# Second attention: probabilities turned in 32x32 blocks on VectorE and placed by transfers within SBUF

### What is the reference?

```python
x = x + L0_attn(layernorm(x))      # 16 heads of 8, causal
x = x + L0_ffn(layernorm(x))       # a fixed linear map
x = x + L1_attn(layernorm(x))      # the stage that is changed
x = x + L1_ffn(layernorm(x))       # 64 experts, 6 of them taken

# L1_attn: q, k, v = h @ Wq, split(h @ Wkv), in 16 heads of 64
scores = einsum("bid,bjd->bij", q, k) * 64 ** -0.5
probs = softmax(scores, axis=2)
out = einsum("bij,bjd->bid", probs, v)     # heads side by side
return out @ Wo + bo
```

### Which lines change?

The attention of the second layer becomes a function of its own, unrolled over all 256 units. TensorE's eight turns of a unit and the two evacuations of them go. Instead VectorE turns each 32x32 block of the probabilities from SBUF to SBUF, 128x1024 elements in one instruction. After every four units (a quad, 2.10 MB) SyncE issues 16 transfers of 128 KB each, in pieces of 512 bytes, that carry the blocks from each band of 32 partitions to each other band. There are two buffers of turned blocks and three of placed quads. The freed PSUM holds a third slot of scores. The order of queries within a block is permuted by the transfers, and the q projection and the spread of the inverse sums write their columns in that order. The v projection becomes three products of split parts in place of one product in float32, and ScalarE in place of VectorE takes its result. Buffers that only the first layer needs are released before the second attention.

```diff
...
-            def transpose(u, at):
-                pe.wait_ge(probs_ready, at(U) + u + 1)
-                n1, n = first_half(u), key_tiles(u)
-                for half, tiles in enumerate((range(n1), range(n1, n))):
-                    if not tiles:
-                        continue
-                    wait(pe, *((evac_act, at(UA) + act_evacs[u]) if half else (evac_dve, at(U) + u)))
-                    for k in tiles:
-                        last = nc.tensor.transpose(probsT_ps[:, half, k - tiles[0], :],
-                                                   probs[:, u % PROBS, k * P:(k + 1) * P], T["ident"][:])
-                    last.then_inc(halves_ready[half], 1)
...
-            def evacuate(u, at):
-                qb, h, t = units[u]
-                if u == UB:
-                    p.wait_parts_stored(dve)
-                dve.wait_ge(halves_ready[0], at(U) + u + 1)
-                n1 = first_half(u)
-                nc.vector.tensor_copy(probsT[place(qb) % 2][:, h, 0:n1, t * P:(t + 1) * P],
-                                      probsT_ps[:, 0, 0:n1, :]).then_inc(evac_dve, 1)
...
-            def evacuate(u, at):
-                qb, h, t = units[u]
-                n1, n = first_half(u), key_tiles(u)
-                if u == UB:
-                    p.wait_parts_stored(act)
-                if n > 1:
-                    act.wait_ge(halves_ready[1], at(UA) + act_evacs[u] + 1)
-                    nc.scalar.activation(probsT[place(qb) % 2][:, h, n1:n, t * P:(t + 1) * P],
-                                         probsT_ps[:, 1, 0:n - n1, :], ACT.Copy).then_inc(evac_act, 1)
...
+class FullPlan:
+    STEPS = L1_PASSES * BATCH
+    PER_STEP = QB * L1_PER * TPB
+    UNITS = STEPS * PER_STEP
+    PER_BLOCK = L1_PER * TPB
+    BLOCKS = UNITS // PER_BLOCK
+    SLOTS, PROBS, TURNED, RING = 3, 2, 2, 3
+    PIECES, QK = 6, 4
+    PIECE_AT = [2, 4, 6, 10, 12, 14]
+    VALUES_AT = [[], [], [], [0, 1], [2], [3, 4], [5], [6, 7]]
+    MIX_AT, SPREAD_AT = 1, 0
+    LOAD_AT, SPLIT_AT = 7, 8
...
+        turned = sb("turned", [P, plan.TURNED, KT, 4, TPB, 32])
+        probsT = sb("probsT", [P, plan.RING, KT, HALF])
...
+            def copy_keys(s, half):
+                columns = slice(half * HALF, (half + 1) * HALF)
+                sp.wait_ge(qk_taken, plan.QK * s + 2 * half + 2)
+                for h, rows in enumerate(HALVES):
+                    for part in (k_hi, k_lo):
+                        sp.dma_start(part[HALVES[1 - h], s % BATCH, h, columns].bitcast(F32),
+                                     part[rows, s % BATCH, h, columns].bitcast(F32)).then_inc(keys_in, 16)
+            def place_quad(m):
+                sp.wait_ge(turned_ready, QUAD * (m + 1))
+                if m >= plan.RING:
+                    sp.wait_ge(values_done, (m - plan.RING) // L1_PER + 1)
+                for a, from_band in enumerate(BANDS):
+                    for c, to_band in enumerate(BANDS):
+                        sp.dma_start(probsT[to_band, m % plan.RING, :, a * P:(a + 1) * P],
+                                     turned[from_band, m % plan.TURNED, :, c].rearrange("p k t i -> p k (t i)")
+                                     ).then_inc(quad_in[m % plan.RING], 16)
...
+            def score(u):
+                s, qb, h, t = plan.unit(u)
+                if u % plan.PER_STEP == 0:
+                    pe.wait_ge(qk_taken, plan.QK * (s + 1))
+                    pe.wait_ge(keys_in, COPIES * (s + 1))
+                wait(pe, probs_ready, u - plan.SLOTS + 1)
+                rows = q[:, s % BATCH, h, (qb * TPB + t) * P:(qb * TPB + t + 1) * P]
+                for c in range(0, SEQ, HALF):
+                    out = scores[:, u % plan.SLOTS, c:c + HALF]
+                    nc.tensor.matmul(out, rows, k_hi[:, s % BATCH, h, c:c + HALF], start=True, stop=False)
+                    last = nc.tensor.matmul(out, rows, k_lo[:, s % BATCH, h, c:c + HALF], start=False, stop=True)
+                last.then_inc(scores_ready, 1)
+            def values(n, k):
+                s = n // QB
+                if k == 0:
+                    for m in (L1_PER * n, L1_PER * n + 1):
+                        pe.wait_ge(quad_in[m % plan.RING], 256 * (m // plan.RING + 1))
+                    pe.wait_ge(v_taken, (plan.PIECES - plan.QK) * (s + 1))
+                    wait(pe, attn_ready, n)
+                for h, rows in enumerate(HALVES):
+                    last = nc.tensor.matmul(out_ps[rows, :], v[:, s % BATCH, k, rows],
+                                            probsT[:, (L1_PER * n + h) % plan.RING, k, :], start=k == 0, stop=k == KT - 1)
+                if k == KT - 1:
+                    last.then_inc(values_done, 1)
...
+            for u in range(U + plan.PER_BLOCK + 2):
+                n, i = divmod(u, plan.PER_BLOCK)
+                if u + 2 < U:
+                    score(u + 2)
+                for k in plan.VALUES_AT[i]:
+                    if 1 <= n <= plan.BLOCKS:
+                        values(n - 1, k)
...
+            def turn(u):
+                m, t = divmod(u, QUAD)
+                dve.wait_ge(probs_ready, u + 1)
+                if t == 0 and m >= plan.TURNED:
+                    before = m - plan.TURNED
+                    dve.wait_ge(quad_in[before % plan.RING], 256 * (before // plan.RING + 1))
+                nc.vector.transpose(turned[:, m % plan.TURNED, :, :, t, :].rearrange("p k c i -> p (k c) i"),
+                                    probs[:, u % plan.PROBS, :].rearrange("p (b i) -> p b i", i=32)).then_inc(turned_ready, 1)
...
+            maximum(0)
+            for u in range(U + plan.PER_BLOCK + 3):
+                n, i = divmod(u, plan.PER_BLOCK)
+                if u + 1 < U:
+                    maximum(u + 1)
+                if u < U:
+                    turn(u)
+                if i == 1 and 1 <= n <= plan.BLOCKS:
+                    invert(n - 1)
+                if i == 0 and n >= 2:
+                    divide(n - 2)
+                if i == 2 and n >= 2:
+                    add_mix(n - 2)
+                if 0 < u <= U and (made := plan.piece_at(u - 1)) is not None and made[1] < plan.QK:
+                    low(*made, side[:])
...
+            def exponentials(u):
+                act.wait_ge(max_ready, u + 1)
+                wait(act, turned_ready, u - plan.PROBS + 1)
+                n, i = divmod(u, plan.PER_BLOCK)
+                wait(act, inv_ready, n - 1)
+                j = u % plan.PER_STEP
+                nc.scalar.activation(probs[:, u % plan.PROBS, :], scores[:, u % plan.SLOTS, :], ACT.Exp,
+                                     bias=neg_max[:, j:j + 1], accum_out=sums[:, n % 2, i:i + 1]).then_inc(probs_ready, 1)
...
```

More of the change, by code:

```diff
@@ L159, in _ @@
                     nc.scalar.activation(T["xnT_hi"][:, columns], tp[:, g, :], ACT.Copy).then_inc(hi_ready, 1)
[L162 to L172, removed]
 def wait(engine, sem, value):
@@ L178, in wait @@
         engine.wait_ge(sem, value)
[L181 to L276, removed]
-                qb, h, t = units[u]
[L278 to L281, removed]
-            def transpose(u, at):
-                pe.wait_ge(probs_ready, at(U) + u + 1)
-                n1, n = first_half(u), key_tiles(u)
-                for half, tiles in enumerate((range(n1), range(n1, n))):
-                    if not tiles:
-                        continue
-                    wait(pe, *((evac_act, at(UA) + act_evacs[u]) if half else (evac_dve, at(U) + u)))
-                    for k in tiles:
-                        last = nc.tensor.transpose(probsT_ps[:, half, k - tiles[0], :],
-                                                   probs[:, u % PROBS, k * P:(k + 1) * P], T["ident"][:])
-                    last.then_inc(halves_ready[half], 1)
[L296 to L337, removed]
-                        i = u % UB
-                        mixes = at(BLK) + (u // UB - plan.lag)
-                        n = at(BLK) + (u // UB - 1)
-                        if (prev := behind(g, b, u, first, 1)) is not None:
-                            _, pb, qb, pg = prev
-                            for k in plan.values(i, block_keys(qb)):
-                                values(k, n, pg, pb, qb)
-                        transpose(u, at)
-                        if prev is not None and i == plan.spread:
-                            side_free(done, n, mixes)
-                            spread(n)
-                        if i == plan.mix and (mixed := behind(g, b, u, first, plan.lag)) is not None:
-                            side_free(done, n + 1, mixes)
-                            mix(mixed[0], mixed[3])
-                        if u in plan.pieces and projects(b, last):
-                            side_free(done, n + (i >= plan.spread), mixes + (i >= plan.mix))
-                            p.tensor(pe, 1 - b, plan.pieces.index(u), side[:], g + b)
-                            done = done + 1
-            p.tensor_first(pe)
-            pe.wait_ge(*T["consts_loaded"])
```

(155 more changed lines are left out.)

339 lines of the change are left out of this document (207 added, 132 removed).

### Where does the old version spend its time?

The page is one execution under the profiler, slowest core; times in us unless marked ns, Lnnn a source line. Parts: engine busy times, 40 slices in busy tenths (PEclk is TensorE's granted clock), DMA queues, the critical chain, the costliest instruction groups (busy, mean ns, idle before and its releaser), DMA issues. The chain is left out here.

```text
span 1584.2 us, 24205 instructions
## 1 busy us (share of the span) xinstructions
PE 1467.3 (93%) x8328; PEld 971.4 (61%) x8328; DVE 1196.2 (76%) x2155; ACT 917.2 (58%) x1548; POOL 141.7 (9%) x157
## 2 busy tenths in 40 slices
PE   6999999975999999999999999999999849999998
PEld 3444444444666666666666666666666538888886
DVE  6888888636877777677777777776776478999998
ACT  2166666633766666566656666665665436666665
POOL 3311122202000000000000000000000001111110
PEclk9999999967999999999999999999999959999999
DMA  6600010001100100010101001010100009666663
GB/s 185 215 29 28 28 32 25 2 1 27 27 19 14 32 18 23 18 26 13 25 20 26 18 13 31 13 26 18 26 14 14 1 15 203 153 154 151 149 152 80
DMA packets 32909, 81.94 MB, mean 52 GB/s; under 512 B 5696, under 2 KB 15552, under 8 KB 28672
## 3 DMA queue, kind: packets, MB, share of 16 engines
q1 hardware_dynamic: 32688, 80.90, 20.8%
q10 hardware_dynamic: 144, 0.07, 0.0%
HBM read 54.07 MB, written 9.96 MB: 40 GB/s over the span
## 5 line engine op out<-in xcount | busy, mean ns | idle before, releaser
L378 DVE TENSOR_REDUCE a_neg_max<-a_scores 128x1 f32<-128x1024 f32 x256 | 313.0, 1223 | 60.0 <-PE a_scores L1074 53.8
L452 ACT ACTIVATE a_probsT<-a_probsT_ps 128x512 f32<-128x512 f32 x256 | 153.1, 598 | 282.4 <-PE a_probsT_ps L292 272.1
L441 ACT ACTIVATE a_probs<-a_scores,a_neg_max 128x1024 f32<-128x1024 f32 x256 | 284.6, 1112 | 41.9 <-DVE a_neg_max L378 41.9
L292 PEld LDWEIGHTS a_probsT_ps<-ident_sb,a_probs 128*128 128x128 f32 x2048 | 228.8, 141 | 122.1 <-issue 104.3
L387 DVE COPY a_probsT<-a_probsT_ps 128x512 f32<-128x512 f32 x256 | 175.7, 686 | 164.4 <-PE a_probsT_ps L292 164.4
L292 PE MATMUL a_probsT_ps<-ident_sb,a_probs 128*128 128x128 f32 x2048 | 272.5, 276 | 1.3 <-DVE a_probsT L387 0.8
L306 PE MATMUL a_out_ps<-a_probsT,a_v 128*64 128x512 f32 x1024 | 247.3, 604 | 20.1 <-DVE a_attnT L399 20.1
L1073 PE MATMUL a_scores<-a_k_hi,a_q 128*128 128x512 f32 x512 | 219.1, 428 | 6.8 <-DMA a_k_lo<-a_k_lo 5.5
L912 ACT ACTIVATE a_probsT<-a_slots 128x1024 f32<-128x1024 f32 (+1 forms) x192 | 153.5, 811 | 107.8 <-PE a_slots L734 106.4
L1074 PE MATMUL a_scores<-a_k_lo,a_q 128*128 128x512 f32 x512 | 202.1, 395 | 0.0
L306 PEld LDWEIGHTS a_out_ps<-a_probsT,a_v 128*64 128x64 f32 x1024 | 65.0, 136 | 139.1 <-issue 117.3
(11 more groups left out here) (183 smaller groups left out, 2151.1 us busy)
## 6 DMA issues: line engine op xcount, KB each, us to landing
moe_comb<-comb_dram SPq DMA_DIRECT2D x64, 512.0 KB, 6.4
a_k_hi<-a_k_hi SPq DMA_DIRECT2D x64, 128.0 KB, 2.3
a_k_lo<-a_k_lo SPq DMA_DIRECT2D x64, 128.0 KB, 2.3
moe_w<-moe_w_dram SPq DMA_DIRECT2D x33, 192.0 KB, 4.8
a_q<-stacks_dram SPq DMA_DIRECT2D x32, 128.0 KB, 2.7
a_k<-stacks_dram SPq DMA_DIRECT2D x8, 512.0 KB, 4.1
stacks_dram<-a_probsT SPq DMA_DIRECT2D x6, 512.0 KB, 5.1
stacks_dram<-a_probsT SPq DMA_DIRECT2D x6, 384.0 KB, 5.3
```

The source lines that it names most:

```text
L292: last = nc.tensor.transpose(probsT_ps[:, half, k - tiles[0], :], probs[:, u % PROBS, k * P:(k + 1) * P], T["ident"][:])
L378: nc.vector.tensor_reduce(neg_max[:, u:u + 1], scores[:, u % 2, 0:key_tiles(u) * P], axis=AX.X, op=ALU.max, negate=True).then_inc(max_read ...
L441: nc.scalar.activation(probs[:, u % PROBS, 0:key_tiles(u) * P], scores[:, u % 2, 0:key_tiles(u) * P], ACT.Exp, bias=neg_max[:, u:u + 1], a ...
L452: nc.scalar.activation(probsT[place(qb) % 2][:, h, n1:n, t * P:(t + 1) * P], probsT_ps[:, 1, 0:n - n1, :], ACT.Copy).then_inc(evac_act, 1)
```

### How long did it take before?

| | before |
|---|---|
| time, median of 3 | 1588.64 us |
| time of the profiled execution | 1585.9 us |
| its span | 1584.2 us |
| mean granted TensorE clock | 0.971 |
| TensorE matmul busy | 1467.3 us (93%) |
| VectorE busy | 1196.2 us (76%) |
| ScalarE busy | 917.2 us (58%) |
| row maxima of the second attention, first and last start | 391.7 and 1245.7 us |

### What did the forecast say?

VectorE was taken to bound the second attention at 2.98 us a unit against 3.42 before: 0.44 us times 256 gains 113 us, 10 us given back for waits, 1589 - 113 + 10 = 1486 us, between 1430 and 1610.

### What happened to the run time?

Slower: a run takes 2.4% more time than it did.

The changed kernel takes 1626.19 us (median of 4 runs, 1615.46 to 1628.41) against 1587.02 us before (median of 4 runs, the three of the first section and one more): 1.0236 times as long, with a 95% interval of 1.021 to 1.0262. It is slower by about 39 us, where 1486 us had been forecast. The ratios given in this document are estimated from all runs, and so differ a little from the quotients of the medians.

The account below looks back on a forecast made before the run.

Parts of the forecast that it names:

- TensorE gets rid of its turns and is no longer the limit on its own: Second attention, TensorE: removing its turns saves 1.06 us a unit and leaves about 2.35 us.
- Before the change a unit takes 3.42 us: Second attention before the change: TensorE never rests, 117 units pass in 400 us, 3.42 us each.
- The pace is set by whichever of VectorE, the queue and the transfer engines has the largest sum, and that is VectorE's 2.98 us a unit.: Second attention: VectorE slowest at 2.98 us a unit, SyncE's queue 2.75, transfers 2.6; the stage gains 113 us.
- 10 us given back for waits: Second attention: 10 us added for waits, as a quad's placement, about 12 us, lasts as long as four units.
- An issue costs 0.61 us: SyncE's queue: 64 placements and 8 key copies in 16 units at 0.61 us each, 44 us, 2.75 us a unit.
- The way to the other side: Placements in 512-byte pieces cost 0.85 us each, 3.83 us a unit, kernel near 1694 us; slower given chance 0.30.
- The bytes, at 226 GB/s, need 2.6 us a unit: Transfer engines, second attention: 9.4 MB in 16 units at 226 GB/s take 42 us, 2.6 us a unit.
- The granted clock stays where it is: TensorE, second attention: it gets short rests, expected to leave its granted clock unchanged.

### Why was the prediction wrong?

The main cause of the kernel being slower than before is a cycle through the one transfer queue. A block's products with the values must all have read their quads before the queue may place the quad that goes over them; its 16 transfers take 10.6 to 11.4 us to issue one after another and about 2 us more to land; only then can TensorE begin the next block's products, and the scores behind them in its instruction stream are late for VectorE. The stage took 878.2 us, 3.44 us a unit of one head and 128 queries, although no engine was busy all the time. With four buffers of placed quads in place of three, and nothing else changed, the kernel took 1593.7 us and not 1626.2, and the stage 852.6 us, as long as before the change (854.0 us).

That cycle doesn't account for all of the distance to the forecast of 1486 us, which wanted about 2.98 us a unit. Without it a unit still took 3.34 us. A second part is the number of transfers: with TensorE's clock kept up by extra products, 8 transfers a quad in place of 16, at the same number of bytes, took 1548.7 us and not 1581.8. Whether it is their total work in the queue or the latency of one quad that costs this was not parted.

Point by point:

- *TensorE gets rid of its turns and is no longer the limit on its own.* Right in direction: it is busy for 328 of 400 us, where it had been busy for 97% of the stage. But that is 2.80 us a unit where 2.35 was forecast; part of its work now runs at half clock, and the values' projection takes three products for one, which the prediction didn't price. The share of each wasn't measured.
- *Before the change a unit takes 3.42 us.* That is the pace of one stretch of 400 us; over the whole stage it was 3.35 us (854.0 us over 255). So 0.07 us a unit, 18 us in all, of the forecast gain were not there to be had.
- *The pace is set by whichever of VectorE, the queue and the transfer engines has the largest sum, and that is VectorE's 2.98 us a unit.* This is the step that failed. VectorE's work was sized well (2.98 us a unit forecast, 2.84 us busy measured, with a turn of 1.235 us where 1.22 was assumed), but a unit took 3.44 us: in a stretch of 400 us VectorE was idle for 68 us, 0.58 us a unit. The largest sum is a pace only if every other step can run ahead far enough, and here the steps wait for one another in a ring with three placed and two turned buffers. (More than two turned buffers were not tried.) Nor was VectorE's the largest sum: the queue worked for 3.04 us a unit.
- *10 us given back for waits.* Mis-sized by more than ten times: 0.58 us a unit times 256 is about 148 us of idle time on VectorE. The prediction had seen that a placement takes about as long as the four units before its buffer is wanted again; it priced that at 10 us and didn't follow the same 12 us to TensorE's products, which stand in one instruction stream with the scores.
- *An issue costs 0.61 us.* The term was too small. 0.61 us is how long the row read for it lasts; the key copies of the kernel before start 0.64 us apart (702.62 and 703.26 us). The placements follow one another every 0.66 to 0.68 us, so the queue worked for about 49 of each 55 us, 3.04 us a unit and not 2.75. The way to the other side that the prediction named (0.85 us an issue, 1694 us) had the right part of the kernel but neither the size nor the mechanism: an issue didn't cost 0.85 us, and with the same issues and a fourth placed buffer 32 us came back. VectorE's wait for a free buffer of turned blocks, which it named, was 22 us in all.
- *The bytes, at 226 GB/s, need 2.6 us a unit.* The rate was right: 172 GB/s at a share of 0.76 is 226 at full. The bytes didn't set the queue's pace: with half of them and the same number of transfers the issues still came every 0.67 us, the engines' share fell from 0.76 to 0.42, and the kernel was 21 us faster (1604.8 us); where these 21 us come from is open.
- *The granted clock stays where it is.* Wrong, at a net cost of about 18 us. At the start of each block TensorE stood idle for about half of 8 us, and its granted clock then fell from 1.00 to 0.50 for some 8 us; the mean of the run went from 0.971 to 0.908. With extra products in that place the clock was 1.00 from 600 to 1000 us and the kernel took 1608.0 us, with their own time in it. The two levels seen, 1.00 and 0.50, are 2.4 and 1.2 GHz. The Trainium skill, "TensorE: Matmul & The Clock Gate", Part 1, says that the gate knows only these two states; the trace agrees, as stretches of 2 us have 1.00 or 0.50, but for those in which it changes.
- *Not in the prediction:* at the end of the stage nothing covers the last placement, and TensorE is idle for 9.2 us. The part behind the last row maximum is 9.5 us longer than before, and with the fourth placed buffer it stayed so (349.5 us against 338.5).

Bunched work on TensorE in the last five units of a block was a rival that the profile itself suggests, as it names TensorE's scores as what ended most of VectorE's idle time. With the extra products in place and half of the score products left out in those units the kernel took 1603.5 us and not 1608.0, only 5 us less, and the waits moved to the queue (15.1 to 34.5 us for a free buffer of turned blocks).

What stays open: with all four at once (a fourth placed buffer, the extra products, half the transfers, lighter scores) the kernel took 1533.3 us, still 47 us above the forecast, with VectorE idle for 9% of the time, mostly ahead of the division, where it takes the products with the values. TensorE was busy for 367 of 400 us there, in part with the extra products themselves, so that they may be a cause of this remainder; that was not tested. Adding the projected block into x one unit earlier, which gives TensorE a buffer back sooner, made the kernel 35 us slower (1660.7 us). TensorE then stood for 62.1 of 400 us ahead of the values' products, where it had stood for 11.4; why by so much is not in the trace.

### What carries over to other kernels?

When work is moved from an engine to a transfer, price it twice: as a load (issues times the time from one to the next) and as a latency (all issues of one buffer, plus landing), and follow that latency round the ring of buffers to the instruction that can't start without it, and to all that stands behind that in the same instruction stream. If a producer waits for a consumer's last read and the consumer for the producer's last piece, the sum of both is the least that a period can be, however idle each engine is. Count issues before bytes, and when the most loaded engine is to change, ask how the one that is relieved will rest, and what its clock does afterwards.

### What did the runs show of the hardware?

- Placements within SBUF issued by SyncE followed one another every 0.66 to 0.68 us, with 128 KB (16 in 10.56 us, or 48 in 33.82 us with 1.2 us of waiting) as with 64 KB (48 in 32.90 us with 0.9 us of waiting). Landing took 2.4 us and 2.0 us (medians). The Trainium skill, "DMA: Bandwidth & Descriptors", Anatomy of one DMA, gives a fixed part of about 2.0 us for a transfer issued by GpSimd, whatever its size. These were issued by SyncE, and half the bytes took off 0.4 us of 2.4; if the time grows evenly with the bytes, that leaves a fixed part of 1.6 us, an estimate from these two medians.
- In pieces of 512 bytes such transfers moved 199 GB/s at a share of 0.87 of the engines (820 to 824 us).
- VectorE turned 128x1024 float32 elements in 32x32 blocks from SBUF to SBUF in 1.235 us, as long as a row maximum over the same elements from PSUM (1.211 us).
